# Subtracting from PSUM instead of from an SBUF copy: low parts of transposed rows, mixes and MLP rows in a four-layer attention kernel

### Which function is being tuned?

```python
def _linear(x, w, b): return x @ w + b                          # float32
# L1, and L3 twice (self, then cross), heads of 32:
y = layer_norm(hidden, ln_w, ln_b)                               # rows 256, columns 512
q, k, v = heads(y @ q_w + q_b), heads(src @ k_w + k_b), heads(src @ v_w + v_b)
attn = softmax(mask(q @ k.T * scale))
hidden = hidden + (merge(attn @ v)) @ o_w + o_b
# the MLP behind L1 and behind L3:
y = layer_norm(hidden, ln2_w, ln2_b)
hidden = hidden + gelu(y @ fc_w + fc_b, approximate=True) @ proj_w + proj_b   # 512 -> 2048 -> 512
```

### What was edited?

Three copies in SBUF go away, and the low part is taken from a PSUM operand in their place. (1) Transposed rows: the transposes go to two score banks instead of the two projection banks; ScalarE makes both high halves from there (it made one), VectorE writes the scaled rows into the two turn banks, second half first, and subtracts from those. The wait for the context split (it shared SBUF with `xt`) goes, and the idle transposes behind the row transposes write the mix bank. (2) Mixes: outside l2 the normalised mix is written over the inverse sums in its own PSUM bank; a bank is free when its low part is made, not when it has been normalised, and the last-but-one mix's steps move up in the order. (3) MLP: the rounded gelu is written first, the full one over its input in PSUM; an up bank is free when the low part is made.

```diff
@@ PE, turnx
-                        banks = [user_bank((kind, st.name, half)) for half in range(2)]
+                        banks = ps_xt
...
-                        keep_clock(IDLE_TURNED)
+                        keep_clock(IDLE_TURNED, ps_mix)
@@ ACT, turnx (before: half 1 alone, into x2[0] and again into xt32)
+                        if i == 1:
+                            act.wait_ge(xt_scaled, n + 1)
+                        for k in range(2 * i, 2 * i + 2):
+                            ins = nc.scalar.activation(
+                                x2[0][:, k * ROWS:(k + 1) * ROWS], ps_xt[i][:, (k % 2) * ROWS:(k % 2 + 1) * ROWS], ACT.Identity,
+                                bias=bias_col(f"{st.name}_lnb", k), scale=bias_col(f"{st.name}_lnw", k))
+                        ins.then_inc(x_high, 1)
@@ DVE, turnx (before: half 0 alone, into xt32)
+                        n, half = 2 * norm_stages.index(st), 1 - i
+                        dve.wait_ge(xt_ready, n + half + 1)
+                        if half == 0:
+                            dve.wait_ge(x_high, x_highs[st.name] - 1)
+                        for k in range(2 * half, 2 * half + 2):
+                            at = slice((k % 2) * ROWS, (k % 2 + 1) * ROWS)
+                            ins = nc.vector.tensor_scalar(ps_scaled[half][:, at], ps_xt[half][:, at], bias_col(f"{st.name}_lnw", k),
+                                                          bias_col(f"{st.name}_lnb", k), ALU.mult, ALU.add)
+                        ins.then_inc(xt_scaled, 1)
@@ DVE, xsplit
-                        if i == 0:
-                            linked(nc.vector.tensor_copy(x2[0][:, at], xt32[:, at]))
-                        else:
-                            dve.wait_ge(in_act, TAKEN[USER["turnx", st.name, 1]])
-                        nc.vector.tensor_tensor(x2[1][:, at], xt32[:, at], raw(x2[0][:, at]), ALU.subtract).then_inc(x_low, 1)
+                        dve.wait_ge(x_high, x_highs[st.name] - 1 + i)
+                        nc.vector.tensor_tensor(x2[1][:, at], ps_scaled[i][:, :], raw(x2[0][:, at]), ALU.subtract).then_inc(x_low, 1)
@@ mixes
+        def mixed_in(st, i):
+            m = MIX0[st.name] + i
+            return mixed32[:, m % 2, 0:st.mix_cols] if st is L2 else mix_bank(st, i)[1]
...
-                        nc.vector.tensor_tensor(mixed32[:, m % 2, 0:st.mix_cols], bank[0], inv_cols[:, 0:st.mix_cols],
+                        nc.vector.tensor_tensor(mixed_in(st, i), bank[0], inv_cols[:, 0:st.mix_cols],
...
-                        pe.wait_ge(mix_taken, MIX0[st.name] + st.mixes - 1)
+                        pe.wait_ge(mixed_low, MIX0[st.name] + st.mixes - 1)
...
-                                pe.wait_ge(mix_taken, m - st.mix_banks + 1)
+                                pe.wait_ge(mix_taken if st is L2 else mixed_low, m - st.mix_banks + 1)
@@ order at the end of a stage
         if i == last_mix - 1 and st.per_tile == 1:
-            return 5 if kind == "take" else 8
+            return 5
@@ MLP
-                            for dst in (hidden32[:, n % 2, e * ROWS:(e + 1) * ROWS],
-                                        hidden2[0][:, (2 * i + e) * ROWS:(2 * i + e + 1) * ROWS]):
+                            for dst in (hidden2[0][:, (2 * i + e) * ROWS:(2 * i + e + 1) * ROWS], src):
                                 ins = nc.scalar.activation(dst, src, ACT.Gelu_apprx_tanh, bias=bias)
...
-                        nc.vector.tensor_tensor(hidden2[1][:, at], hidden32[:, n % 2, :], raw(hidden2[0][:, at]), ALU.subtract
+                        nc.vector.tensor_tensor(hidden2[1][:, at], ps_up[n % 4][:, :], raw(hidden2[0][:, at]), ALU.subtract
...
-                            pe.wait_ge(h_high, n - 3)
+                            pe.wait_ge(h_low, n - 3)
```

More of the change, by code:

```diff
@@ L330 @@
         USERS.append(((_kind, _st.name, _i), "part"))
-    elif _kind == "turnx" and _i == 1:
-        USERS.append(((_kind, _st.name, _i), "act"))
     elif _kind == "rstd":
         USERS.append(((_kind, _st.name, _i), "y"))
-    elif _kind in ("v", "turnx", "mean", "var"):
+    elif _kind in ("v", "mean", "var"):
         USERS.append(((_kind, _st.name, _i), "dve"))
@@ L349 @@
         USERS_BEFORE[_st.name] = _n
-    elif _kind in ("k", "q", "v", "turnx", "mean", "var", "rstd"):
+    elif _kind in ("k", "q", "v", "mean", "var", "rstd"):
         _n += 1
@@ L442, in program @@
         w2 = pair("w", [P, SPLIT_SLOTS, PIECE])
-        chunk32 = sb("chunk32", [P, 2, BANK])
         chunk2 = sb("chunk_parts", [P, 2, 2, BANK], F32R)
@@ L455, in program @@
         key_add = mask_add[:, 0, :]
-        hidden32 = chunk32
         hidden2 = [q_stack[:, :, :].rearrange("p a n -> p (a n)"), k_stack[:, :, :].rearrange("p a n -> p (a n)")]
@@ L465, in program @@
         ps_up = ps_score + ps_turn[0:1]
+        ps_xt, ps_scaled = ps_score[0:2], ps_turn
         scratch = {(kind, name, i): nc.dram_tensor(f"scratch_{kind}_{name}_{i}",
@@ L477, in program @@
         w_high, w_high_dve, w_ready, w_used = sem("w_high"), sem("w_high_dve"), sem("w_ready"), sem("w_used")
-        in_ready, in_act, in_dve = sem("projected"), sem("projected_taken_act"), sem("projected_taken_dve")
+        in_ready, in_dve = sem("projected"), sem("projected_taken_dve")
+        xt_ready, xt_scaled = sem("xt_ready"), sem("xt_scaled")
         part_high, part_low = sem("part_high"), sem("part_low")
@@ L525, in program @@
             x_splits[st.name] = total
-        x_highs = {st.name: sum(2 if s in conv_xs else 1 for s in STAGES[:n + 1]) for n, st in enumerate(STAGES)}
+        x_highs = x_splits
         c_splits_before = {st.name: sum(kind == "csplit" for kind, _, _ in PLAN[:PLAN.index(("norm", st, 0))]) for st in norm_stages}
@@ L807, in _ @@
                             nc.scalar.activation(x2[0][:, e * COLS:(e + 1) * COLS], stage_x(st)[:, e, :], ACT.Copy).then_inc(x_high, 1)
[L808 to L818, removed]
+                    elif kind == "turnx":
+                        n = 2 * norm_stages.index(st)
+                        act.wait_ge(xt_ready, n + i + 1)
+                        if i == 1:
[5 more added lines that the diff above has]
+                        ins.then_inc(x_high, 1)
                     elif kind in ("qtake", "ktake"):
@@ L885, in _ @@
                             act.wait_ge(in_ready, USER["out", "l2", 2 * (i // st.group_mixes // 2 - 2) + 1] + 1)
-                        src = mixed32[:, m % 2, 0:st.mix_cols]
+                        src = mixed_in(st, i)
                         name = f"{st.name}_v"
@@ L896, in _ @@
                         act.wait_ge(up_ready, n + 1)
-                        if n >= 2:
-                            act.wait_ge(h_low, n - 1)
                         for e in range(2):
@@ L1020, in _ @@
                             ins.then_inc(xn_ready, 1)
[L1021 to L1031, removed]
+                    elif kind == "turnx":
+                        n, half = 2 * norm_stages.index(st), 1 - i
[7 more added lines that the diff above has]
+                        ins.then_inc(xt_scaled, 1)
+                        dve.wait_ge(xt_scaled, n + i + 1)
                     elif kind in ("qpart", "kpart"):
@@ L1121, in _ @@
                         linked(nc.vector.tensor_copy(inv_cols[:, 0:st.mix_cols], bank[1]))
-                        if m >= 2:
+                        if st is L2:
                             dve.wait_ge(mixed_low, m - 1)
-                        nc.vector.tensor_tensor(mixed32[:, m % 2, 0:st.mix_cols], bank[0], inv_cols[:, 0:st.mix_cols],
+                        nc.vector.tensor_tensor(mixed_in(st, i), bank[0], inv_cols[:, 0:st.mix_cols],
                                                 ALU.mult).then_inc(mix_taken, 1)
@@ L1130, in _ @@
                         dve.wait_ge(mixed_high, m + 1)
-                        src, high, low = mixed32[:, m % 2, 0:st.mix_cols], raw(mixed2[0][:, at]), mixed2[1][:, at]
+                        src, high, low = mixed_in(st, i), raw(mixed2[0][:, at]), mixed2[1][:, at]
                         name = f"{st.name}_v"
@@ L1232, in wait_taken @@
                 def wait_taken(n):
-                    pe.wait_ge({"act": in_act, "dve": in_dve, "y": y_ready, "part": part_low}[USERS[n][1]], TAKEN[n])
+                    pe.wait_ge({"dve": in_dve, "y": y_ready, "part": part_low}[USERS[n][1]], TAKEN[n])
                 def have_weights(key):
@@ L1274, in _ @@
                                 if e == 1 and k % 2 == 1:
-                                    ins.then_inc(in_ready, 1)
-                        keep_clock(IDLE_TURNED)
+                                    ins.then_inc(xt_ready, 1)
+                        keep_clock(IDLE_TURNED, ps_mix)
                     elif kind in ("ksel", "qsel"):
```

### Where does the old version spend its time?

The page is one execution under the profiler, slowest core; times in us unless marked ns, Lnnn a source line. Parts: engine busy times, 40 slices in busy tenths (PEclk is TensorE's granted clock), DMA queues, the critical chain, the costliest instruction groups (busy, mean ns, idle before and its releaser), DMA issues. The chain is left out here.

```text
span 673.2 us, 11544 instructions; the slowest of 8 cores (665.3 to 673.2 us)
## 1 busy us (share of the span) xinstructions
PE 571.1 (85%) x4170; PEld 457.3 (68%) x4170; DVE 434.1 (64%) x831; ACT 311.5 (46%) x788; POOL 274.5 (41%) x151
## 2 busy tenths in 40 slices
PE   0898998777789969999999999969775697678997
PEld 0665676775579859887887785658744487546985
DVE  5787783559668874566446556544897345986575
ACT  2588995136632214446436446423456212683321
POOL 6432003041157986674463371224341424103694
PEclk9998999788899989999999999998966897789999
DMA  7190300857025544868747947100760095502350
GB/s 225 48 212 11 96 1 2 209 142 197 1 67 175 177 161 147 260 173 203 198 143 194 243 135 216 33 1 1 188 203 2 16 237 138 156 2 63 118 161 34
DMA packets 38103, 84.00 MB, mean 125 GB/s; under 512 B 4256, under 2 KB 19232, under 8 KB 38048
## 3 DMA queue, kind: packets, MB, share of 16 engines
q1 hardware_dynamic: 38048, 83.28, 44.9%
HBM read 70.15 MB, written 13.11 MB: 124 GB/s over the span
## 5 line engine op out<-in xcount | busy, mean ns | idle before, releaser
L792 POOL TENSOR_TENSOR w_low<-w_raw,w_high 128x1024 fp32r<-128x1024 f32 (+1 forms) x88 | 211.7, 2411 | 124.2 <-DVE w_high L990 120.1
L789 POOL TENSOR_SCALAR w_high<-w_raw 128x1024 fp32r<-128x1024 f32 (+1 forms) x50 | 51.0, 1020 | 254.0 <-PE in L410 157.0
L867 ACT ACTIVATE probs<-score,neg_max 128x512 f32<-128x512 f32 x128 | 88.8, 694 | 37.7 <-DVE neg_max L1082 36.7
L1407 PE MATMUL turn<-ident,probs 128*128 128x128 f32 x560 | 90.7, 288 | 9.0 <-ACT probs L867 8.6
L1407 PEld LDWEIGHTS turn<-ident,probs 128*128 128x128 f32 x560 | 71.3, 147 | 25.4 <-ACT probs L867 13.2
L1082 DVE TENSOR_REDUCE neg_max<-score 128x1 f32<-128x512 f32 x128 | 84.2, 681 | 2.0 <-PE score L1391 1.7
L877 ACT ACTIVATE turned<-turn 128x512 f32<-128x512 f32 x105 | 62.4, 594 | 37.0 <-PE turn L1407 36.9
L867 ACT ACTIVATE probs<-probs,neg_max 128x256 f32<-128x256 f32 x96 | 47.8, 499 | 37.8 <-DVE neg_max L1094 37.7
L1442 PE MATMUL mix<-turned,v 128*32 128x128 f32 (+2 forms) x608 | 56.9, 356 | 2.2 <-DVE mixed L1125 1.5
L408 PE MATMUL in<-x_high,w_high 128*128 128x256 f32 (+1 forms) x132 | 41.6, 315 | 10.4 <-DVE x_low L1008 6.9
L408 PE MATMUL in<-c_high,w_high 128*128 128x256 f32 (+1 forms) x100 | 32.1, 321 | 21.1 <-DVE c_low L994 16.0
(11 more groups left out here) (174 smaller groups left out, 1429.2 us busy)
## 6 DMA issues: line engine op xcount, KB each, us to landing
w_raw<-in_weights SPq DMA_DIRECT2D x82, 512.0 KB, 6.1
k_stack<-scratch_k_l SPq DMA_DIRECT2D x14, 512.0 KB, 7.7
scratch_k_l<-chunk_parts SPq DMA_DIRECT2D x8, 512.0 KB, 3.4
scratch_q_l<-chunk_parts SPq DMA_DIRECT2D x8, 512.0 KB, 3.7
q_stack<-scratch_q_l SPq DMA_DIRECT2D x14, 256.0 KB, 7.0
k_stack<-scratch_k_l SPq DMA_DIRECT2D x24, 128.0 KB, 6.1
k_stack<-scratch_k_l3c SPq DMA_DIRECT2D x16, 128.0 KB, 6.7
bias_row<-in_bias_rows SPq DMA_DIRECT2D x5, 256.0 KB, 8.0
```

Source lines behind the costliest of these rows:

```text
L789: nc.gpsimd.tensor_scalar(high, src, 1.0, 1.0, ALU.mult, ALU.mult).then_inc(w_high, 1)
L792: nc.gpsimd.tensor_tensor(low, src, raw(high), ALU.subtract).then_inc(w_ready, 1)
L867: ins = nc.scalar.activation(probs[:, u % PROB_SLOTS, e * st.keys:(e + 1) * st.keys], src[:, e * st.keys:(e + 1) * st.keys], ACT.Exp, scal ...
L1407: ins = nc.tensor.transpose(turn_bank(st, i)[:, a:a + P], probs[:, u % PROB_SLOTS, b:b + P], ident[:, :])
```

### What were the times without the change?

| | |
|---|---|
| time, median of 3 runs | 675.71 us (672.72 to 675.81) |
| time of the profiled execution | 674.97 us |
| its span, slowest of 8 cores | 673.2 us (cores 665.3 to 673.2) |
| TensorE busy | 571.1 us, 85% |
| VectorE busy | 434.1 us, 64% |
| ScalarE busy | 311.5 us, 46% |
| GpSimd busy | 274.5 us, 41%, of which `w_low` 211.7 us |

### What was predicted before the run?

TensorE was taken as the limit, except where it waits for VectorE at normed stages' heads and MLP ends. Gains 2 + 1.5 + 3 + 2 - 1.8 - 1 = 5.7 us, plus 1 us, gave 669.0 us (8 in 10: 662.0 to 675.0).

### What happened to the run time?

The kernel now needs 2.5% less time.

| | before | after |
|---|---|---|
| time, median of 4 runs | 675.76 us (672.72 to 676.76) | 658.91 us (656.7 to 669.35) |
| ratio to before | | 0.9748, 95% interval 0.9707 to 0.9789 |
| time of the profiled execution | 674.97 us | 660.01 us |
| VectorE busy, slowest core (all cores) | 434.1 us (429.4 to 434.1) | 394.4 us (394.4 to 410.3) |
| GpSimd busy, slowest core | 274.5 us | 268.4 us |

What follows compares the result with a forecast made beforehand.

Steps and rivals of the forecast that it cites:

- the excess: Two-SBUF-operand subtractions: 1497 ns in MLPs, 1266 ns on rows, against 692 ns with PSUM; read as VectorE held up by GpSimd.
- The MLPs give 3.5 us: MLP ends: 1 us of the last subtraction, about the same at the first MLP's end, 1.5 us for earlier weight casts.
- the 12.9 us: VectorE work saved over 16 MLP subtractions, about 0.8 us each; most was expected to be hidden behind TensorE.
- Three heads that were not held up: Stage heads without a hold: two more scalings replace one cast, about 0.6 us longer each, 1.8 us in all.
- The head of l3c gives 3 us: Head of l3c: VectorE's steps go from 6.8 to 3.4 us; TensorE gains about 3 us.
- that of l1 2 us: Head of another stage, not named in the prediction: about as much left as l3c's 2.8 us, counted as 2 us.
- The end of l3s loses 1 us: End of l3s: a projection after the normalised mix waits for two more steps, about 1 us lost.
- the mixes' low parts win 1 us: Mixes: low parts no longer held up, 1 us gained.
- The strongest way to slower: Waits merely move to GpSimd's weight pieces; longer heads and held banks leave 679 us; slower by over 0.5% had chance 0.09.

### Why the prediction fell short

The forecast was 669.0 us and 658.9 us were measured. The main cause of the gain is that VectorE no longer waits for GpSimd. GpSimd makes low parts of weights for 206 to 212 us of the run, and a VectorE subtraction with both operands in SBUF did not get through until GpSimd's running operation had ended; with one operand in PSUM it did. On all eight cores of the old kernel, the 32 row subtractions that began while GpSimd worked on a weight took 1405 to 2845 ns and the other 48 took 691 to 694 ns; in the new kernel all 80 took 678 to 693 ns, 24 of them begun under such an operation. The cause is shown by cutting GpSimd's weight operations to 8 of 1024 columns, with constants in place of the rest: the old kernel's MLP subtractions then fell from 1497 to 693 ns and its row subtractions from 1266 to 693 ns with their operands left in SBUF, and the new kernel was ahead no more: l1 took 54.2 us in the old and 54.4 us in the new, l3c 61.3 and 61.4 us, where 63.0 and 57.5 us, 70.4 and 64.6 us stood with GpSimd at work. The Trainium skill, "SBUF — State Buffer", section "SBUF: two separate sides", says this of the port pair that VectorE and GpSimd share: "an **exclusive lock**, not a bandwidth split", taken by a VectorE operation in a two-port mode, or by one with two SBUF inputs, the latter only against a GpSimd operation that reads SBUF. The trace agrees: at the head of l3c three VectorE operations ended 0.3 to 0.5 us behind a GpSimd operation each, and the subtraction with one PSUM operand took 685 to 692 ns with GpSimd at work.

Below, the head of a stage is what lies between its first normalised rows and its first score; its time is the sum of two medians over cores, up to the last low part and from there on.

Point by point:

- *The same subtraction takes 692 ns with a PSUM operand, and the excess is a hold by GpSimd.* Right. After the change the 16 MLP and 10 row subtractions take 685 to 692 ns in the mean.
- *The MLPs give 3.5 us; most of the 12.9 us is hidden behind TensorE.* About right in size: m1 got 2.0 us shorter and m3 1.2 us, with their heads 0.7 us longer each, so some 4.6 us were won in the MLPs. With the MLP alone put back to SBUF, cores at a granted clock of 1.00 lost some 3 us in m1 and 2 us in m3.
- *Three heads that were not held up get 0.6 us longer each.* Right: from the first normalised rows to the last low part m1 went from 5.2 to 5.9 us and m3 from 4.4 to 5.1 us. l3s lost 0.4 us.
- *The head of l3c gives 3 us and that of l1 2 us.* This is the step that failed. They gave 6.5 and 4.7 us, 11.2 us in place of 5. VectorE's own work, from the start of the row transposes to the last low part, got 3.4 us shorter in l3c and 2.6 us in l1, about as forecast, but two other terms stood at nothing in the sum.
  - The clock. The two gaps in TensorE's work while it waited for the two low parts (2.28 and 1.72 us in l3c) were followed by projections at half the granted clock, 0.50 (the 1.2 GHz level) against 1.00 (2.4 GHz) now. The forecast priced the matmuls behind the wait at an unchanged rate, and even deducted the six that ran between the gaps. The stretch from the last low part to the first score got 1.3 us shorter in l1 and 2.2 us in l3c (medians). With the gaps of the old kernel filled with idle transposes, and the held-up subtractions left alone, no core fell to 0.50 there, and in l3c the stretch took 6.8 us, not 9.3 us, on a core at 1.00; the kernel as a whole got no faster by it on that chip (1.0019 of its time, interval 0.9964 to 1.0073).
  - The bank. The idle transposes ahead of the row transposes, and so these too, waited for a projection bank that VectorE was still reading. The row transposes began 1.42 us after the normalisation did in both stages, and now begin 0.60 us after it (medians), as score banks are free: 0.8 us in each, 1.6 us. The new order as a whole won nothing without GpSimd, though: with GpSimd's weight operations cut, both kernels' heads took 12.1 us, as from the first row transpose to the last low part the new one then needs 4.5 us and the old one 3.7 us.
- *The end of l3s loses 1 us to a bank held longer, and the mixes' low parts win 1 us.* Missed in the sum: l0 and l3s together got 2.2 us shorter. Outside l2 no low part of a mix is held any more, where single ones took up to 2.55 us and not 0.48 us. How much of the 2.2 us is theirs stays open: with the mixes alone put back the kernel took 0.9931 of the old one's time on its chip, with too wide an interval to tell.
- *The strongest way to slower, a wait that only moves to weight pieces.* It did not come: GpSimd's low parts took 2505 to 2523 ns each in the mean on the cores before, and 2445 to 2493 ns after.

Putting only the scaled rows back into SBUF, with all the rest of the new structure kept, made the heads 3.4 us (l1) and 4.5 us (l3c) longer, and 4.5 and 4.6 us on the four cores with the higher clock: about 8 to 9 of the 11.2 us come from the operand's place, the clock's share included. The cast that the change removed had been held too: at the head of l3c it took 1.6 us, and 0.43 us where GpSimd was idle.

### What carries over to other kernels?

Where GpSimd works for long, look for VectorE groups whose mean is far above that of a like operation with a PSUM operand; here these were waits for GpSimd, and an operand left in PSUM ended them at no cost to the operation itself (692 ns, against 693 ns with both operands in SBUF and GpSimd's work cut). Price such a wait by what TensorE does behind it as well: if the gap is followed by rows at a granted clock of 0.50, the matmuls behind it take 0.21 us each and not 0.12 us until the clock is back. A gain measured once need not be the gain elsewhere: the same change gave 2.5% where the granted clock was 1.00 in the MLPs, and 1.0% where it was 0.81 to 0.86 in the first of them.

### What was not expected of the hardware?

- Gaps of 2.28 and 1.72 us, with 0.9 us of matmuls between them, were followed by a granted clock of 0.50 for the next 3.4 us and of 0.62 on average for 3 us more; one gap of 1.20 us left it at 1.00. The length of a gap alone does not tell: with the scaled rows put back into SBUF, a gap of 2.54 us at the head of l1 left the clock of one core at 1.00.
- GpSimd's plain copy-like operation (`w_high`, 1.2 us) also held a VectorE subtraction, not its two-operand form alone: the first one at the head of l3c took 1.4 us and ended 0.5 us behind it.
- Operations of VectorE that the change did not touch are still exposed: casts of weights took 1206 to 1313 ns in the mean on the cores before, 1016 to 1157 ns after, and 686 to 688 ns in the old kernel with GpSimd's weight parts cut.
- Not every VectorE operation on SBUF alone is held: the statistics of a row tile (128x512, in SBUF) took 694 to 695 ns where they began under a GpSimd weight operation, and 693 to 697 ns elsewhere.
